# Softmax over the chunks split into parts beside three dense octets, second-stage quads three steps later

## The chip, the cores and the metric

The kernel runs on one core of one Trainium2 chip. The metric is the device time of the whole program in microseconds, from a median of runs.

## What is computed

Two graph layers with residual and layer norm over x, 100,000 nodes by 128 features in float32, with 25,000 edges sorted by destination. Cut to what matters:

```python
# layer 0: softmax of the edges' scores within each destination, weighted sum of gathered rows
gathered = x[src]; scores = gathered @ W0
w = exp(scores - segment_max(scores, dst)[dst])
w_norm = w / max(segment_sum(w, dst), 1e-20)[dst]
x = layernorm(x + segment_sum(w_norm[:, None] * gathered, dst))
# layer 1: filters from edge_weight through W1, W2; a product of messages per destination; W3
bf = ssp(ssp(exp(-128 * (weight[:, None] - muk) ** 2) @ W1 + b1) @ W2 + b2)
msg = x[src] * edge_attr * bf * smooth_cutoff(weight)[:, None]
out = layernorm(x + ssp(segment_prod(msg, dst) @ W3 + b3))
```

## The kernel before, in words

Most nodes have no edge, so the kernel does the whole chain for all rows as if they had none ("dense" work) and redoes the rows that have edges. Rows go through in 98 octets (NO) of 8 x 128 rows; edges in 49 quads (NQ) of 4 x 128 edges.

Stage A runs steps 0 to 99. In each, SP loads an octet three steps ahead, VectorE takes the row statistics two ahead (`dense_stats`, L541) and computes variances and a scale (`second_variance` L681 and L684, `second_scale` L688), TensorE fills two banks of octet i with identity products (`fill`, L1250, L1251) and adds correction terms to octet i-1 (`add_terms`, L1267), ScalarE takes the square sums of octet i from the banks (L1095) and evacuates octet i-2 from its two banks with the scale (`dense_out`, L1119). The banks come in two pairs, so a fill of octet i waits until octet i-2 is evacuated, bank by bank (`o_ready`). Every other step does a pair's first variance and a three-way split of the statistics, with which TensorE makes transposes (L1257).

Beside this, steps 0 to 48 (`step_a1`) find the source's position for a quad (L723, L1278, L733) and its scores (L745). Steps 49 on (`step_a2`) handle the second stage: in step 49+q VectorE weights quad q (`weigh`, L849) and TensorE transposes it (L1328); a step later VectorE scans it (`running_sum`, L844) and TensorE transposes it back (L1337); a step later VectorE adds the node rows (`node_sums`, L858) and SP stores the sum to `node_rows` (L401). Its scan needs a broadcast row of `decay_flat`, loaded by SP two steps ahead at most.

Between the two loops stands the softmax over chunks: the scores are laid out as 98 chunks of 256, scanned for a running maximum in each chunk, joined over chunks by a carry (a 1 x 98 row that TensorE lays out and VectorE scans), exponentiated by ScalarE (L1143, L1144), summed in the same manner, divided, and brought back as weights `bw` and the decay (L788 to L830). VectorE, TensorE and ScalarE do this with nothing else in between; the semaphores `soft_dve`, `soft_pe` and `soft_act` tie them.

The order of work on each engine is written out by hand: TensorE, ScalarE and SP loop over steps, VectorE's stage is unrolled. An engine's queue is worked in the order in which the code issues it.

When all octets and sums are stored, stage B (`step_b`, 53 steps) gathers the updated rows, does layer 1 for each quad, and scatters the final rows with GpSimd's indirect DMAs.

Of the kernel before, what the change touches and what calls it, by code (L numbers as in the profile page):

```python
# [4 lines left out]
P = 128  # L5
OCT = 8
QUAD = 4
QE = QUAD * P
EPS = 1e-5
BIG = 1e37  # L10
SKIP = 1 << 20
# [84 lines left out]
def gnn_kernel(nc, x, src_tiles, dst_tiles, next_tiles, weight_tiles, src_flat, dst_flat, weight_flat, attr,  # L96
# [20 lines left out]
    with ctx:  # L117
# [202 lines left out]
        A2 = (NQ, a2lo, max(a2lo, (NO - 4) // 4 * 4), NO + 2)  # L320
# [7 lines left out]
        def _(sp):  # L328
# [54 lines left out]
            def step_a2(i, k, r):  # L383
# [3 lines left out]
                q, s, h = back(q, s, h, NQ)  # L387
# [7 lines left out]
                q, s, h = back(n, s, h, NQ)  # L395
# [10 lines left out]
            sweep4(sp, *A1, step_a1)  # L406
            sp.wait_ge(cont_ready, 1)
# [5 lines left out]
            sweep4(sp, *A2, step_a2)  # L413
# [102 lines left out]
        def _(dve):  # L516
# [252 lines left out]
            for j in range(QUAD):  # L769
                use_found(NQ - 1, j)  # L770


            dve.wait_ge(c_found, QUAD * NQ)
            dve.wait_ge(c_score, QUAD * NQ)
            dve.wait_ge(find_used, 2 * NQ)
            ch.add(v.scalar_tensor_tensor(tmp_t[:, :], tile1[:, :], float(P), hit[:, :], ALU.mult, ALU.add))
            ch.add(v.tensor_scalar(src_code[:, :], hit[:, :], 0.0, float(SKIP), ALU.is_equal, ALU.mult))
            ch.settle()
            ch.link(v.scalar_tensor_tensor(row_idx[:, :], tmp_t[:, :], -float(P + 1), src_code[:, :], ALU.add, ALU.add))
            v.sem_inc(rows_found, 1)  # L780


            soft = Chain(dve, soft_dve, 0)
            soft.begin(0)
            v.sem_inc(soft_dve, 1)
            soft.n = 1
            dve.wait_ge(soft_pe, 2)
            soft.link(v.tensor_copy(score_c[:, :], E0[0:H, 0:256]))  # L788
            soft.link(v.tensor_tensor_scan(max_c[:, 1:257], pen_c[:, :], score_c[:, :], -BIG, ALU.add, ALU.max))
            assert soft.n == 3  # L790
            dve.wait_ge(soft_pe, 4)
            soft.add(v.tensor_copy(rowbuf[:, :], E1[0:1, 0:2 * P]))
            soft.link(v.memset(carry_row[:, 0:1], -BIG))
            soft.link(v.tensor_tensor_scan(carry_row[0:1, 1:H + 1], rowbuf[0:1, P:P + H], rowbuf[0:1, 0:H], -BIG,
                                           ALU.add, ALU.max))
            assert soft.n == 6
            dve.wait_ge(soft_pe, 5)
            soft.link(v.tensor_copy(max_c[:, 0:1], E2[0:H, 0:1]))
            soft.link(v.tensor_tensor_scan(max_c[:, 1:257], pen_c[:, :], score_c[:, :], max_c[:, 0:1], ALU.add,
                                           ALU.max))  # L800
            soft.add(v.tensor_tensor(da_c[:, :], max_c[:, 0:256], pen_c[:, :], ALU.add))
            soft.add(v.tensor_tensor(db_c[:, :], score_c[:, :], max_c[:, 1:257], ALU.subtract))
            soft.settle()
# [12 lines left out]
            assert soft.n == 16
            dve.wait_ge(soft_pe, 8)
            soft.link(v.tensor_copy(carry_c[:, :], E2[0:H, 0:1]))
            soft.link(v.tensor_tensor_scan(den_c[:, :], decay_c[:, :], bw_c[:, :], carry_c[:, :], ALU.mult, ALU.add))
            soft.add(v.tensor_scalar(da_c[:, :], den_c[:, :], 1e-20, None, ALU.max))  # L820
            soft.link(v.tensor_tensor(den_c[:, :], den_c[:, :], bw_c[:, :], ALU.subtract))
            soft.link(v.reciprocal(da_c[:, :], da_c[:, :]))
            soft.add(v.tensor_tensor(bw_c[:, :], bw_c[:, :], da_c[:, :], ALU.mult))
            soft.link(v.tensor_tensor(decay_c[:, :], den_c[:, :], da_c[:, :], ALU.mult))
            v.sem_inc(decay_ready, 1)
            assert soft.n == 23

            dve.wait_ge(soft_pe, 10)
            for g in range(2):
                soft.add(v.tensor_copy(bw[:, g:NT:2], E0[:, g * H:(g + 1) * H]))  # L830
            soft.settle()
            v.sem_inc(sums_ready, 1)
# [28 lines left out]
            def step_a2(i, s, h):  # L861
# [21 lines left out]
                def weighted(n):  # L883
                    if live(qw, NQ):
                        weigh(qw, sw)
# [525 lines left out]
```

## Time and profile before

| | |
|---|---|
| median of 3 runs | 1149.96 us (1149.63 to 1150.77) |
| the profiled execution's own time | 1149.28 us |
| its span, first to last instruction | 1147.5 us |
| busy in the span | VectorE 1072.6 us (93%), ScalarE 974.2 (85%), GpSimd 805.9 (70%), TensorE matmuls 688.6 (60%) |
| steps 0 to 48, end of the search | until 302.3 us |
| softmax over the chunks | until 321.5 us |
| steps 49 to 99 | until 584.5 us |
| stage B | from 588.2 us on |

Times in the trace are microseconds from the span's start. An engine's idle time is only of weight where others wait for it. The granted clock is TensorE's: 1.00 is 2.4 GHz, 0.50 is 1.2 GHz.

### The profile page before, as it was taken

How to read it: one execution, taken by the hardware profiler on the slowest of the kernel's cores; microseconds unless marked ns; L12 is line 12 of the kernel's file. 1: busy time of each engine (PE TensorE's matmuls, PEld its weight loads, DVE VectorE, ACT ScalarE, POOL GpSimd, SP SyncE). 2: the span in 40 equal slices, each digit the busy share in tenths (PEclk: the TensorE clock that was granted, in tenths of full speed). 3: DMA queues.
4: the chain of work that ended last, by engine and by line, in shares of the span. 5: the costliest groups of instructions: out<-in, count | busy, mean ns of one | idle time of the engine just before them, and what ended most of it. 6: DMA issues, size and time to landing. Idle time of an engine off the chain costs nothing.

```text
span 1147.5 us, 21377 instructions
## 1 busy us (share of the span) xinstructions
PE 688.6 (60%) x2844; PEld 364.3 (32%) x2913; DVE 1072.6 (93%) x4731; ACT 974.2 (85%) x3781; POOL 805.9 (70%) x788
## 2 busy tenths in 40 slices
PE   0577777777467777777826555555555555555550
PEld 0333333333233333333313332332332332233230
DVE  8999999999889999999938999999999999999993
ACT  1599999999579999999947998998998899899882
POOL 6777767777747777777037677777777777777644
PEclk9999999999789999999966668668767767866875
DMA  6588888888479999999853443443544444354320
GB/s 175 161 272 285 285 270 271 291 279 256 146 240 345 335 342 342 337 344 342 284 163 101 118 116 104 131 127 114 126 138 117 122 138 127 113 136 133 118 78 29
DMA packets 160924, 228.08 MB, mean 199 GB/s; under 512 B 22496, under 2 KB 103104, under 8 KB 160854
## 3 DMA queue, kind: packets, MB, share of 16 engines
q1 hardware_dynamic: 135766, 191.14, 50.8%
q0 software_dynamic: 25088, 36.32, 12.5%
q14 instruction: 64, 0.52, 0.2%
q8 instruction: 6, 0.10, 0.0%
HBM read 165.39 MB, written 77.09 MB: 211 GB/s over the span
## 4 chain that ended last, share of the span: by engine, by line
POOL 30%; DVE 23%; ACT 21%; issue 20%; PE 3%; DMA 1%; SPq 1%; ACTq 1%; DVEq 0%; POOLq 0%; another core or an unknown queue 0%
POOL out_dram L506 17%; POOL gathered L463 13%; ACT work L1119 9%; ACT ajunk L1095 8%; DVE work L541 6%; DVE junk L733 4%; DVE junk L745 2%; DVE work L723 2%; PE bank L1250 1%; ACT work L1086 1%; ACT work L1085 1%; ACT work L1102 1%; DVE work L844 0%; DVE tile L737 0%; DVE work L681 0%
## 5 line engine op out<-in xcount | busy, mean ns | idle before, releaser
L1250 PE MATMUL bank<-work,ident 128*128 128x512 f32 x392 | 219.3, 642 | 105.2 <-ACT work L1119 90.6
L463 POOL DMA_INDIRECT gathered<-node_rows,row_idx x196 | 206.0, 1051 | 104.2 <-issue 60.7
L506 POOL DMA_INDIRECT out_dram<-work,out_idx x196 | 197.8, 1009 | 85.9 <-issue 57.3
L463 POOL DMA_INDIRECT gathered<-in_x,src_i x196 | 204.4, 1043 | 68.0 <-issue 60.9
L463 POOL DMA_INDIRECT work<-in_x,out_idx x196 | 197.4, 1007 | 75.1 <-issue 53.7
L1352 PE MATMUL bank<-work,w2s 128*128 128x512 f32 x98 | 100.7, 1131 | 212.0 <-DVE work L1013 212.0
L1119 ACT ACTIVATE work<-bank,work 128x128 f32<-128x128 f32 x784 | 221.1, 417 | 2.3 <-DVE work L688 0.4
L1095 ACT ACTIVATE ajunk<-bank 128x128 f32<-128x128 f32 x784 | 204.0, 290 | 21.4 <-ACT work L1086 12.0
L1095 ACT ACTIVATION_READ_ACCUMULATOR ajunk<-bank 128x1 f32 x784 | 173.6, 221 | 0.0
L541 DVE BATCH_NORM_STATS2 work<-work 128x6 f32<-128x128 f32 x784 | 172.1, 279 | 0.1
L1250 PEld LDWEIGHTS bank<-work,ident 128*128 128x128 f32 x392 | 63.5, 192 | 168.4 <-ACT work L1119 95.1
L1165 ACT ACTIVATE work<-work,ones 128x512 f32<-128x512 f32 x147 | 105.8, 720 | 1.7
L1356 PE MATMUL bank<-work,w1s 128*128 128x512 f32 x98 | 91.1, 1034 | 17.8 <-ACT work L1214 17.8
L1352 PEld LDWEIGHTS bank<-work,w2s 128*128 128x128 f32 x98 | 23.8, 302 | 225.1 <-DVE work L1013 126.5
L1163 ACT ACTIVATE work<-work 128x512 f32<-128x512 f32 x147 | 91.6, 623 | 1.7
L1363 PEld LDWEIGHTS bank<-w3s,work 128*128 128x128 f32 x392 | 73.7, 262 | 34.2 <-issue 30.7
L1221 ACT ACTIVATE work<-work 128x128 f32<-128x128 f32 x196 | 80.0, 479 | 1.8 <-DVE work L1048 1.8
L1363 PE MATMUL bank<-w3s,work 128*128 128x128 f32 x392 | 69.1, 336 | 8.3 <-DVE work L991 4.6
L1002 DVE BATCH_NORM_STATS2 work<-gathered 128x6 f32<-128x128 f32 x196 | 54.8, 279 | 13.7 <-DMA gathered<-node_rows,row_idx 13.7
L733 DVE SCALAR_TENSOR_TENSOR junk<-bank,src_code,iota 128x128 f32<-128x128 f32 x196 | 63.4, 343 | 0.0
L991 DVE TENSOR_TENSOR_SCAN work<-work 128x512 f32<-128x512 f32 x49 | 62.5, 1275 | 0.0
L844 DVE TENSOR_TENSOR_SCAN work<-work,bank 128x512 f32<-128x512 f32 x49 | 62.0, 1266 | 0.0
(206 smaller groups left out, 1802.2 us busy)
## 6 DMA issues: line engine op xcount, KB each, us to landing
work<-in_x SPq DMA_DIRECT2D x98, 512.0 KB
out_dram<-work SPq DMA_DIRECT2D x97, 512.0 KB
work<-decay_flat SPq DMA_DIRECT2D x49, 256.0 KB
node_rows<-work SPq DMA_DIRECT2D x49, 256.0 KB, 4.7
work<-in_weight_flat SPq DMA_DIRECT2D x49, 256.0 KB, 4.3
work<-cont_flat SPq DMA_DIRECT2D x49, 256.0 KB, 3.8
work<-in_attr SPq DMA_DIRECT2D x48, 256.0 KB, 2.9
gathered<-node_rows SPq DMA_DIRECT2D x47, 256.0 KB, 3.0
```

The source lines that it names most:

```text
L463: nc.gpsimd.indirect_dma_start(dst, None, table, bass.IndirectOffsetOnAxis(ap=idx[:, t:t + 1], axis=0), bounds_check=bound, oob_is_err=Fal ...
L506: nc.gpsimd.indirect_dma_start(out, bass.IndirectOffsetOnAxis(ap=out_idx[:, t:t + 1], axis=0), o[s][:, j, :], None, bounds_check=last_node ...
L541: ins = v.bn_stats(st[i // 2 % 2][:, i % 2 * OCT + j, :], xo[i % 4][:, j, :])
L733: cf.add(v.scalar_tensor_tensor(junk[:, j % 2, :], codes, src_code[:, bass.ds(QUAD * q + j, 1)], iota[:, :], ALU.is_equal, ALU.mult, accum ...
L1095: qs_c.add(a(ajunk[:, j % 2, :], D[s][j // QUAD][:, (j % QUAD) * P:(j % QUAD + 1) * P], ACT.Square, accum_out=qsum[s][:, j:j + 1]))
L1119: ins = a(oo[s][:, j, :], D[s][b][:, (j % QUAD) * P:(j % QUAD + 1) * P], ACT.Copy, scale=scale[s][:, j:j + 1])
L1163: chain.add(a(l, l, ACT.Exp, scale=-1.0))
L1165: chain.add(a(l, l, ACT.Ln, bias=one))
L1250: mm(D[s][b][:, :], ident[:, :], xo[k][:, QUAD * b:QUAD * (b + 1), :], start=True, stop=False)
L1352: mm(Z2[qs][:, :], w2[:, :], h1, start=True, stop=True).then_inc(z2_done, 1)
L1356: mm(Z1[s][:, :], w1[:, :], e0, start=True, stop=True).then_inc(z1_done, 1)
L1363: ins = mm(Z3[qs][:, j * P:(j + 1) * P], prod[qs][:, j * P:(j + 1) * P], w3[:, :], start=False, stop=(j == QUAD - 1))
```

## The change: what it does

The softmax on VectorE becomes a function of eight parts, that on TensorE one of six. Of VectorE's, parts 0 to 2 run inside step 49, parts 3 and 4 (which waits for ScalarE) in step 50 and parts 5 to 7 in step 51; TensorE runs two parts in each of the steps 49, 50 and 51, the first behind the fills, the second behind the correction terms and the transposes of the statistics. ScalarE's two exponentials move into step 50, behind the second evacuation. The last search results (part 0) stand in step 49 too. Quad q is weighted in step 52+q (`EDGES = NQ + 3`), and everything that follows for it comes three steps later as well, so stage A gets three steps more at its end, with quads alone. SP stores `decay_flat` behind its step 51.

```diff
+        FREE = 3
+        EDGES = NQ + FREE
-        A2 = (NQ, a2lo, max(a2lo, (NO - 4) // 4 * 4), NO + 2)
+        A2 = (NQ, a2lo, max(a2lo, (NO - 4) // 4 * 4), NO + 2 + FREE)
...
             sweep4(sp, *A1, step_a1)
+            for i in range(NQ, EDGES):
+                step_a2(i, i % 4, i // 4)
             sp.wait_ge(cont_ready, 1)
...
-            sweep4(sp, *A2, step_a2)
+            sweep4(sp, EDGES, *A2[1:], step_a2)
...
+            def softmax(part):
+
+                if part == 0:
+                    for j in range(QUAD):
+                        use_found(NQ - 1, j)
...
+                if part == 3:
+                    dve.wait_ge(soft_pe, 5)
+                    soft.link(v.tensor_copy(max_c[:, 0:1], E2[0:H, 0:1]))
...
-                qw, sw, hw = back(i, s, h, NQ)
+                qw, sw, hw = back(i, s, h, EDGES)
...
                 def beside_split(n):
+                    if i < EDGES and n in (0, 2) and (i, n) != (NQ + 1, 2):
+                        softmax((1, 4, 6)[i - NQ] + n // 2)
...
                 def weighted(n):
                     if live(qw, NQ):
                         weigh(qw, sw)
+                    elif i < EDGES:
+                        softmax((0, 3, 5)[i - NQ])
...
-            straight(NQ, NO + 2, step_a2)
+            straight(NQ, NO + 2 + FREE, step_a2)
...
+            def softmax_weights():
+                act.wait_ge(soft_dve, 11)
+                a(decay_c[:, :], da_c[:, :], ACT.Exp).then_inc(soft_act, 1)
+                a(bw_c[:, :], db_c[:, :], ACT.Exp).then_inc(soft_act, 1)
...
                 if live(n, NO):
                     dense_out(n, s, h, 1)
+                if softmax:
+                    softmax_weights()
...
             def step_a2(i, k, r):
+                if isinstance(i, int) and i < EDGES:
+                    fill(i, k, r)
+                    softmax(2 * (i - NQ))
+                    add_terms(i - 1, (k - 1) % 4, r + (k - 1) // 4)
+                    if k % 2 == 0:
+                        transpose_stats(2 * r + k // 2, k // 2)
+                    softmax(2 * (i - NQ) + 1)
+                    return
```

Three places of the order follow, in pieces. First TensorE before, from the last search product of step 48 over the whole softmax to the fill of octet 49 (`bank5` to `bank7` hold the softmax, `bank2` and `bank3` octet 49).

```order
L1278 MATMUL bank6<-work 128x129 x7
L1304 MATMUL bank5<-ident,score 98x128 [waits soft_dve]
L1305 MATMUL bank5<-ident,score 98x128
L1307 MATMUL bank6<-ident,max_c 1x98 [waits soft_dve]
L1308 MATMUL bank6<-ident,pass_c 1x98
L1310 MATMUL bank7<-ones,carry_row 98x1 [waits soft_dve]
L1312 MATMUL bank6<-ident,den_c 1x98 [waits soft_dve]
L1313 MATMUL bank6<-ident,da_c 1x98
L1315 MATMUL bank7<-ones,carry_row 98x1 [waits soft_dve]
L1318 MATMUL bank5<-ident,bw_c 128x98 [waits soft_dve]
L1318 MATMUL bank5<-ident,bw_c 128x98
L1250 MATMUL bank2<-work,ident 128x512 [waits o_ready_0,x_in_1]
```

Now TensorE after, from the end of step 49 through step 50.

```order
L1331 MATMUL bank6<-ident,max_c 1x98 [waits soft_dve]
L1332 MATMUL bank6<-ident,pass_c 1x98
L1270 MATMUL bank0<-work,ident 128x512 [waits o_ready_0,x_in_2]
L1271 MATMUL bank0<-c3,ones_bf 128x512
L1270 MATMUL bank1<-work,ident 128x512 [waits o_ready_1]
L1271 MATMUL bank1<-c3,ones_bf 128x512
L1335 MATMUL bank7<-ones,carry_row 98x1 [waits soft_dve]
L1287 MATMUL bank2<-rhs_sel,work 128x512 [waits c_qsum,stat_copied]
L1287 MATMUL bank3<-rhs_sel,work 128x512
L1277 MATMUL bank4<-ident_bf,work 128x128 [waits stat_copied,c_split]
L1277 MATMUL bank4<-ident_bf,work 128x128
L1338 MATMUL bank6<-ident,den_c 1x98 [waits soft_dve]
```

The carry product (L1310, now L1335) stood directly behind its inputs; it now stands behind the two fills of octet 50, each of which waits for an evacuation (`o_ready`).

VectorE before, from the row indices to the step-49 scale, over the first softmax rows:

```order
L779 SCALAR_TENSOR_TENSOR row_idx<-tmp_t,src_code 128x196 [waits setup_dve]
L788 COPY score_c<-bank5 98x256 [waits setup_dve,soft_pe]
L789 SCALAR_TENSOR_TENSOR max_c<-pen_c,score_c 98x256 [waits soft_dve]
L792 COPY rowbuf<-bank6 1x256 [waits soft_pe,soft_dve]
L793 MEMSET carry_row 1x1
L794 SCALAR_TENSOR_TENSOR carry_row<-rowbuf 1x98 [waits soft_dve]
```

And VectorE after, from the row indices to the scale of octet 48 (L693) that ScalarE's next evacuation waits for:

```order
L788 SCALAR_TENSOR_TENSOR row_idx<-tmp_t,src_code 128x196 [waits setup_dve]
L689 TENSOR_TENSOR work<-work 128x8 [waits setup_dve,c_var2]
L794 COPY score_c<-bank5 98x256 [waits soft_pe]
L795 SCALAR_TENSOR_TENSOR max_c<-pen_c,score_c 98x256 [waits soft_dve]
L546 BN_STATS work<-work 128x6 [waits x_in_3,soft_dve]
L546 BN_STATS work<-work 128x6
L799 COPY rowbuf<-bank6 1x256 [waits soft_pe]
L800 MEMSET carry_row 1x1
L801 SCALAR_TENSOR_TENSOR carry_row<-rowbuf 1x98 [waits soft_dve]
```

Dense statistics (L546) now stand between the softmax rows, and the octet's own variance rows (L689, later L693) stand behind softmax rows that wait for TensorE.

Last, VectorE's end of stage A, before (from the last weighting on):

```order
L849 TENSOR_TENSOR work<-gathered,bw 128x512 [waits bx_T]
L684 TENSOR_TENSOR work<-work 128x8 [waits c_var2]
L858 TENSOR_TENSOR work<-bank7,work 128x512 [waits u_stored_0,xd_in_1,r_T]
L688 TENSOR_TENSOR work<-work 128x8 [waits c_r2]
L844 SCALAR_TENSOR_TENSOR work<-work,bank6 128x512 [waits r_T,scan_done,bx_T,arow_in_1]
L681 TENSOR_TENSOR work<-work 128x8 [waits c_qsum,c_split]
L684 TENSOR_TENSOR work<-work 128x8 [waits c_var2]
L858 TENSOR_TENSOR work<-bank7,work 128x512 [waits u_stored_1,xd_in_2,r_T]
L688 TENSOR_TENSOR work<-work 128x8 [waits c_r2]
L844 SCALAR_TENSOR_TENSOR work<-work,bank5 128x512 [waits r_T,scan_done,bx_T,arow_in_0]
L858 TENSOR_TENSOR work<-bank7,work 128x512 [waits u_stored_0,xd_in_3,r_T]
```

and after, from the last dense row (L693, the scale of octet 97) on:

```order
L693 TENSOR_TENSOR work<-work 128x8 [waits c_r2]
L854 SCALAR_TENSOR_TENSOR work<-work,bank6 128x512 [waits r_T,scan_done,bx_T,arow_in_1]
L859 TENSOR_TENSOR work<-gathered,bw 128x512 [waits bx_T]
L868 TENSOR_TENSOR work<-bank7,work 128x512 [waits u_stored_1,xd_in_0,r_T]
L854 SCALAR_TENSOR_TENSOR work<-work,bank5 128x512 [waits r_T,scan_done,bx_T,arow_in_0]
L859 TENSOR_TENSOR work<-gathered,bw 128x512 [waits bx_T]
L868 TENSOR_TENSOR work<-bank7,work 128x512 [waits u_stored_0,xd_in_1,r_T]
L854 SCALAR_TENSOR_TENSOR work<-work,bank6 128x512 [waits r_T,scan_done,bx_T,arow_in_1]
L868 TENSOR_TENSOR work<-bank7,work 128x512 [waits u_stored_1,xd_in_2,r_T]
L854 SCALAR_TENSOR_TENSOR work<-work,bank5 128x512 [waits r_T,scan_done,bx_T,arow_in_0]
L868 TENSOR_TENSOR work<-bank7,work 128x512 [waits u_stored_0,xd_in_3,r_T]
```

Behind the last dense row there stood one scan and one sum; there now stand four of each.

## Rows read from the trace of the kernel before

**Rows 1.** Windows: the stretch, its length, busy us per engine, granted clock, DMA

```profile
302.28:321.50 19.22, 4.57 (x18) 2.53 (x19) 12.74 (x40) 2.78 (x10) 14.96 (x15) 0.54 0.13 34
...
321.50:571.40 249.90, 192.02 (x776) 94.97 (x795) 235.92 (x944) 237.88 (x1318) 160.94 (x162) 0.99 0.97 331
```

**Rows 2.** Timeline of VectorE over the softmax: start, duration, row, idle before

```profile
302.28 0.34 DVE L733 SCALAR_TENSOR_TENSOR junk<-bank,src_code,iota 128x128 f32<-128x128 f32 x1
...
304.29 0.36 DVE L779 SCALAR_TENSOR_TENSOR row_idx<-tmp_t,src_code 128x196 int32<-128x196 f32 x1
305.57 0.42 DVE L788 COPY score_c<-bank 98x256 f32<-98x256 f32 x1 [0.92 <-PE bank L1305]
...
307.71 0.41 DVE L792 COPY rowbuf<-bank 1x256 f32<-1x256 f32 x1 [0.98 <-PE bank L1308]
...
309.18 0.16 DVE L798 COPY max_c<-bank 98x1 f32<-98x1 f32 x1 [0.65 <-PE bank L1310]
...
312.24 0.69 DVE L808 TENSOR_TENSOR_SCAN den_c<-decay_c,bw_c 98x256 f32<-98x256 f32 x1 [0.86 <-ACT bw_c L1144]
...
315.95 0.16 DVE L818 COPY carry_c<-bank 98x1 f32<-98x1 f32 x1 [0.64 <-PE bank L1315]
...
320.82 0.43 DVE L830 COPY bw<-bank 128x98 f32<-128x98 f32 x2 [0.68 <-PE bank L1318]
321.47 0.17 DVE L681 TENSOR_TENSOR work<-work 128x8 f32<-128x8 f32 x1 [0.22 <-DVE bw L830]
321.55 0.69 DVE L849 TENSOR_TENSOR work<-gathered,bw 128x512 f32<-128x512 f32 x1
...
324.74 0.17 DVE L565 SCALAR_TENSOR_TENSOR work<-work 128x16 f32<-128x16 f32 x1
...
336.56 0.16 DVE L681 TENSOR_TENSOR work<-work 128x8 f32<-128x8 f32 x1
```

**Rows 3.** Timeline of ScalarE: last copy, exponential, first evacuation of step 52

```profile
301.43 0.40 ACT L1111 ACTIVATE work<-bank 128x256 bf16<-128x256 f32 x1
311.41 0.42 ACT L1143 ACTIVATE decay_c<-da_c 98x256 f32<-98x256 f32 x1 [9.59 <-DVE da_c L804]
...
336.15 1.16 ACT L1119 ACTIVATE work<-bank,work 128x128 f32<-128x128 f32 x4
```

**Rows 4.** Timeline of TensorE: fills at low and full clock, transposes, terms

```profile
320.57 1.96 PE L1250 MATMUL bank<-work,ident 128*128 128x512 f32 x2
...
322.75 1.85 PE L1250 MATMUL bank<-work,ident 128*128 128x512 f32 x2
...
325.09 0.60 PE L1328 MATMUL bank<-ident,work 128*128 128x128 f32 x4
...
328.69 1.12 PE L1250 MATMUL bank<-work,ident 128*128 128x512 f32 x2 [0.41 <-ACT work L1119]
...
329.86 0.60 PE L1267 MATMUL bank<-rhs_sel,work 128*128 128x512 bf16 x2
```

**Rows 5.** Windows, columns as in rows 1: the granted clock around pauses

```profile
302.00:304.00 2.00, 0.00 (x0) 0.00 (x0) 1.86 (x15) 0.00 (x0) 1.70 (x2) 0.98 0.10 26
304.00:306.00 2.00, 0.67 (x2) 0.26 (x2) 1.04 (x4) 0.00 (x0) 1.39 (x3) 0.50 0.08 17
...
580.00:584.00 4.00, 0.66 (x4) 0.42 (x4) 1.83 (x4) 3.60 (x15) 0.00 (x0) 0.98 0.49 174
```

**Rows 6.** Timelines of VectorE and ScalarE at the end of stage A

```profile
581.79 1.28 DVE L844 TENSOR_TENSOR_SCAN work<-work,bank 128x512 f32<-128x512 f32 x1
583.82 0.69 DVE L858 TENSOR_TENSOR work<-bank,work 128x512 f32<-128x512 f32 x1 [0.75 <-PE bank L1337]
...
581.95 2.17 ACT L1119 ACTIVATE work<-bank,work 128x128 f32<-128x128 f32 x8 [0.37 <-DVE work L688]
```

**Rows 7.** DMA issues: count, size, median us from issue to landing

```profile
node_rows<-work SPq DMA_DIRECT2D x49, 256.0 KB, 4.7
...
work<-cont_flat SPq DMA_DIRECT2D x49, 256.0 KB, 3.8
```

More of the change, by code:

```diff
@@ L386, in step_a2 @@
                 q, s, h = at(i, k, r, 0)
-                q, s, h = back(q, s, h, NQ)
+                q, s, h = back(q, s, h, EDGES)
                 if live(q, NQ):
@@ L394, in step_a2 @@
                     store_dense(n, s, h)
-                q, s, h = back(n, s, h, NQ)
+                q, s, h = back(n, s, h, EDGES)
                 if live(q, NQ):
@@ L768, in _ @@
             straight(0, NQ, step_a1)
[L769 to L779, printed above, removed]
@@ L862, in step_a2 @@
                 k, ks, kh = back(i, s, h, 1)
-                qr, sr, hr = back(i, s, h, NQ + 1)
-                qn, sn, hn_ = back(i, s, h, NQ + 2)
-                qw, sw, hw = back(i, s, h, NQ)
+                qr, sr, hr = back(i, s, h, EDGES + 1)
+                qn, sn, hn_ = back(i, s, h, EDGES + 2)
+                qw, sw, hw = back(i, s, h, EDGES)
                 def rows(*tiles):
@@ L1302, in _ @@
             eh, e1_ = ident[0:H, 0:H], ones[0:1, 0:1]
-            pe.wait_ge(soft_dve, 1)
-            nc.tensor.transpose(E0[0:H, 0:P], score[:, 0:NT:2], ident[:, :]).then_inc(soft_pe, 1)
-            nc.tensor.transpose(E0[0:H, P:2 * P], score[:, 1:NT:2], ident[:, :]).then_inc(soft_pe, 1)
-            pe.wait_ge(soft_dve, 3)
-            mm(E1[0:1, 0:H], max_c[:, 256:257], eh, start=True, stop=True).then_inc(soft_pe, 1)
-            mm(E1[0:1, P:P + H], pass_c[:, 1:2], eh, start=True, stop=True).then_inc(soft_pe, 1)
@@ L1316, in _, with softmax @@
-            pe.wait_ge(soft_dve, 23)
-            for g in range(2):
-                nc.tensor.transpose(E0[:, g * H:(g + 1) * H], bw_c[:, g * P:(g + 1) * P], eh).then_inc(soft_pe, 1)
-            def step_a2(i, k, r):
+            def softmax(part):
+                if part == 0:
+                    pe.wait_ge(soft_dve, 1)
+                    nc.tensor.transpose(E0[0:H, 0:P], score[:, 0:NT:2], ident[:, :]).then_inc(soft_pe, 1)
+                    nc.tensor.transpose(E0[0:H, P:2 * P], score[:, 1:NT:2], ident[:, :]).then_inc(soft_pe, 1)
+                if part == 1:
+                    pe.wait_ge(soft_dve, 3)
+                    mm(E1[0:1, 0:H], max_c[:, 256:257], eh, start=True, stop=True).then_inc(soft_pe, 1)
+                    mm(E1[0:1, P:P + H], pass_c[:, 1:2], eh, start=True, stop=True).then_inc(soft_pe, 1)
+                if part == 2:
+                    pe.wait_ge(soft_dve, 6)
+                    mm(E2[0:H, 0:1], carry_row[0:1, 0:H], e1_, start=True, stop=True).then_inc(soft_pe, 1)
+                if part == 3:
+                    pe.wait_ge(soft_dve, 13)
+                    mm(E1[0:1, 0:H], den_c[:, 255:256], eh, start=True, stop=True).then_inc(soft_pe, 1)
+                    mm(E1[0:1, P:P + H], da_c[:, 255:256], eh, start=True, stop=True).then_inc(soft_pe, 1)
+                if part == 4:
+                    pe.wait_ge(soft_dve, 16)
+                    mm(E2[0:H, 0:1], carry_row[0:1, 0:H], e1_, start=True, stop=True).then_inc(soft_pe, 1)
+                if part == 5:
+                    pe.wait_ge(soft_dve, 23)
+                    for g in range(2):
+                        nc.tensor.transpose(E0[:, g * H:(g + 1) * H], bw_c[:, g * P:(g + 1) * P], eh).then_inc(soft_pe, 1)
@@ L1321, in step_a2 @@
+            def step_a2(i, k, r):
+                if isinstance(i, int) and i < EDGES:
[6 more added lines that the diff above has]
+                    return
                 dense_step(i, k, r)
                 j, s, h = at(i, k, r, 0)
-                q, qs, qh = back(j, s, h, NQ)
+                q, qs, qh = back(j, s, h, EDGES)
@@ L1331, in step_a2 @@
                     transpose_stats(2 * r + k // 2, k // 2)
-                q, qs, qh = back(i, s, h, NQ + 1)
+                q, qs, qh = back(i, s, h, EDGES + 1)
                 if live(q, NQ):
```

122 lines of the change are left out of this document (63 added, 59 removed).

## The prediction, made before the changed kernel ran

> **What bounds the kernel now.** I read the page first, then busy time by stretches, then the timelines of VectorE, ScalarE and TensorE around the softmax, and last the end of stage A. Stage A has 98 dense octets. Steps 0 to 48 carry the search and the scores, steps 49 to 97 the quads of the second stage; between them stands the softmax over the chunks. In that gap, 302.28 to 321.50 us, ScalarE is busy 2.78 of 19.22 us and TensorE 4.57 [rows 1]: the dense work stands still. In the stretch behind it (321.5 to 571.4) ScalarE is busy 237.88 of 249.90 us and VectorE 235.92 [rows 1]. ScalarE sets the pace there, and some 47 steps in it make 5.3 us a step. So time can be won only in the gap, and it can be lost where quads run with no dense octet beside them, at the end of stage A. Stage B behind it starts when all stores have landed; it isn't touched and shifts as a block.
>
> **What the gap costs now.** VectorE does the last search results and the row indices from 302.28 to 304.65, then the softmax until 321.47 [rows 2]. Step 49 starts at 321.47 and step 52 at 336.56 (its first row, L681) [rows 2]. ScalarE's first evacuation of step 52 is at 336.15 [rows 3]. These are the marks to beat.
>
> **The new three steps, worked through.** No instruction is added or dropped; steps 49 to 51 hold the dense work of an octet each plus two or three softmax parts. VectorE's work: dense step 49 runs 321.47 to 324.91 with one weighting of 0.6 in it [rows 2], so about 2.8 us a step, 8.5 for three. The softmax with the 2.4 us ahead of it runs 302.28 to 321.47, 19.2 us, less its waits of 0.92, 0.98, 0.65, 0.86, 0.64, 0.68 [rows 2] and another of 0.97 like the second (L812): 13.5 us. Together 22.0 us. Were nothing waited for, step 52 would start at 324.3 instead of 336.56. But the parts are tied to TensorE and ScalarE in program order, and there the waits come back:
>
> Step 49. ScalarE finishes the old step's copy at 301.83 [rows 3] and evacuates octet 47 in 1.05 us a bank, banks free at 302.8 and 303.9. TensorE's fill of octet 49 takes 1.17 us a bank at full clock (328.69 to 329.86) [rows 4] and ends at 305.2; only behind it come the score transposes. VectorE has its row indices at 304.75 and gets the scores at 305.95 (0.70 after the transposes start): 1.1 us of wait. Copy and scan to 307.1; two statistics; the carry row at 308.1 (0.98 after the scan); the step ends at 311.3. ScalarE needs VectorE's scale of octet 48, which now stands behind parts 0 to 2, at 310.0; it has waited since 307.75.
>
> Step 50. The carry product (softmax part 2 on TensorE) stands behind both fills of octet 50, and the second fill needs bank 1 of octet 48, which ScalarE frees at 312.95 (1.0 us, then 0.65 for the pair's deviations, then 1.0 from 310.05). So the product starts at 314.2, and VectorE, free since 311.4, goes on at 314.8: 3.4 us of wait. The part takes 2.2 us (309.18 to 311.38, 0.86 ahead of 312.24); ScalarE has its exponentials at 317.04, after 4 us idle; VectorE goes on 0.83 later, 317.87 [rows 2, 3], scans for 1.3, finishes the split and statistics in 2.3, and ends the step at 321.4.
>
> Step 51. The split's transposes at 321.1 come before the next two carry products, so VectorE waits to 322.3; the second carry product stands behind the fills of octet 51, whose banks are free at 322.8 and 323.9. At full clock it answers at 325.7 (wait 2.4). Then 4.2 us to the decay (315.95 to 320.14, 0.68 ahead of 320.82) [rows 2], the weights, six statistics and the variance: step 52 starts at 333.55 on VectorE, and ScalarE evacuates octet 50 from 332.3. Against 336.15 that is a lead of 3.85 us.
>
> **The clock takes most of this back.** TensorE had no work in 302 to 304; its granted clock was 0.98 there and 0.50 (1.2 GHz) in 304 to 306 [rows 5], and two fills at that level start 2.2 us apart (320.57, 322.75) instead of 1.17 [rows 4]. In the schedule above TensorE does nothing from 315.3 to 321.1. So I put the fills of octets 51 and 52 at the low level: the carry product of step 51 answers at 327.9 (2.2 later), and octet 52's squares lose 0.9. Ahead of step 50's fills the gap is 3.5 us. The rows leave both open: after a pause from before 302 the clock had fallen by 304, yet the stretch 580 to 584, with 0.66 us of work near its end, still had 0.98 [rows 5]. I take full clock there; 1.0 us more if not. The small products run at full clock in step 49, not at 0.50 as before: 0.25 back. Lead: 3.85 - 2.2 - 0.9 + 0.25 = **1.0 us**; bounds 3.9 (full throughout) and -0.2.
>
> From step 52 on, ScalarE has the same 46 octets in front of it as before. Steps 52 to 54 lack part of the quads' VectorE work, but ScalarE sets the pace there: nothing gained. The octets end one microsecond earlier.
>
> A rule against the change: TensorE takes matmuls in program order. The row: the first weighting started at 321.55 and took 0.69 [rows 2], so its quad could be transposed from 322.3 on, but TensorE began the transposes at 325.09 [rows 4], behind a fill and the terms that stand ahead of them in its program. The Trainium skill (PSUM — Partial Sum Buffer, Engine vs sequencer instructions) says that matmuls start and complete in program order and only weight loads may run ahead. By that rule the carry products can't pass the fills, as in my sum; without it the lead would be near that of the first rival.
>
> **The end of stage A.** Before, step 98 scans the last quad (581.79), step 99 sums it (583.82, until 584.5), and its store goes right behind; the last octet is evacuated until 584.12 [rows 6]. Both strands end together. Now, when the octets are done, the scan in step 98 is that of quad 45, and three rounds more follow: scan, transposes, sum, with the next weighting inside the wait. One round is 583.82 - 581.79 + 0.61 = 2.64 us [rows 6], three 7.9. What hid these three quads before was ScalarE's dense work; there is none beside them now. VectorE is all that is queued, and everybody waits for it. The decay row of quad 48 is issued by SP after the scan of quad 46 and is wanted 4.1 us later; a broadcast of that size lands in 3.8 us [rows 7] after an issue of 0.35: 0.1 to 0.5 late. I take **8.3 us**. Bounds: 7.5 with the weighting and waits perfectly laid, 9.8 if a store's landing of 4.7 us [rows 7], which the sum two rounds later waits for, or the low clock holds each round by another 0.5.
>
> SP's queue: the decay store now stands behind SP's step 51, and with its landing delays the load of octet 55 to about 334. It is wanted after 340. GpSimd's gathers from quad 9 on wait for the first sum, now three steps later, and have nine buffers in hand at the end. Both at nothing.
>
> **Sum.** -1.0 + 8.3 = +7.3 us. The profiled execution took 1149.28 us (span 1147.5); 1149.28 + 7.3 = **1156.6 us**. It lies 0.7 below the median of the runs shown, 1149.96, which is inside their scatter.
>
> **Rivals.** (A) *The parts hide.* If the two carry products are answered without waiting for fills, because ScalarE frees banks sooner than I lay it out, some 6 us of wait (3.4 and 2.4, and the clock stays up) go: lead about 10, sum -10 + 8.3 = -1.7, **1147.6**; half of it gives 1151 to 1152. For it: VectorE's work is only 22.0 us. Against it: each bank waits for a scale that VectorE computes behind the parts. It decides at a lead of 10.6: beyond that the kernel is faster by over 0.2%. (B) *The end is free.* If the octets finished last anyway, the rounds would hide: -1.0, **1148.3**. Against it: both strands ended within 0.4 us of each other [rows 6]. (C) *The end costs more.* Rounds held by landings of the decay rows and of the stores, and no lead: +0.2 + 9.8 = +10, **1159.3**, up to 1161 if loads come late after the decay store. (D) *Faster drains.* Without dense work on its queues a round of 2.0 us and full clock throughout: 6.0 - 3.9 = +2.1, **1151.4**. Nothing in [rows 6] shows such a round: VectorE alone needs 1.2 + 0.6, and the transposes between them 0.8.
>
> **Chances.** Forecast (1153 to 1159) 0.66; A 0.14 (half of it past the bound); B 0.03; C 0.12; D 0.05. Under 0.2% (2.3 us) this kernel's measurement can't tell a change. Faster: half of A and little of the rest, 0.08; same: the rest of A, B, D, 0.13; slower 0.79. The range 1151 to 1161 leaves out A's far half, B and what lies beyond C.
>
> **What would show it.** In the profile after: step 52's first VectorE row at about 335.7 (333.5 to 336.8), with VectorE waiting some 3.4 us on TensorE ahead of the max carry copy and 2.4 to 4.6 ahead of the denominator's; ScalarE idle about 4 us ahead of its exponentials; granted clock at 0.5 in part of 316 to 340; the last octet's evacuation ending near 583; the last sum near 592 in four sums 2.6 to 3 us apart; stage B as long as before. Wrong, if step 52 starts before 328, if the rounds take under 2.2 us, or if stage B changes its length.

## The result and the profile after

| | median | range | runs |
|---|---|---|---|
| before | 1149.80 us | 1148.46 to 1150.77 | 4 |
| after | 1159.05 us | 1156.88 to 1159.80 | 4 |

The ratio is 1.008, with a 95% interval of 1.0068 to 1.0092: 9.25 us slower, where 7.3 were forecast. The profiled execution took 1158.85 us, its span is 1157.1.

To compare kernels whose rows have moved I use the same marks in every trace: the start of VectorE's first row of a dense step, and SP's first load of stage B.

| stretch | before | after | difference | forecast |
|---|---|---|---|---|
| start to step 48 | 296.77 | 296.76 | 0.0 | 0 |
| step 48 to 54 (the gap) | 50.48 | 50.60 | +0.1 | -1.0 |
| step 54 to 98 | 231.95 | 232.93 | +1.0 | 0 |
| step 98 to stage B | 9.02 | 17.46 | +8.4 | +8.3 |
| stage B to the end | 559.28 | 559.35 | +0.1 | 0 |

**The gap.** TensorE and ScalarE do now have work in it. The windows of after (the stretch, its length, busy us of TensorE's matmuls and weight loads, VectorE, ScalarE and GpSimd, the granted clock, the DMA share, GB/s):

```profile
302.28:321.50 19.22, 8.84 (x26) 3.36 (x26) 13.31 (x64) 10.01 (x54) 14.72 (x15) 0.81 0.50 150
308.00:310.00 2.00, 0.00 (x0) 0.00 (x0) 1.90 (x11) 0.86 (x6) 1.43 (x2) 1.00 0.39 128
310.00:312.00 2.00, 1.49 (x2) 0.54 (x3) 0.53 (x4) 1.97 (x9) 1.55 (x2) 0.66 0.17 38
312.00:314.00 2.00, 2.00 (x4) 0.81 (x3) 0.00 (x0) 0.07 (x1) 1.53 (x2) 0.50 0.64 241
331.00:332.00 1.00, 0.00 (x0) 0.00 (x0) 0.96 (x3) 0.00 (x0) 0.00 (x0) 0.55 0.00 0
336.00:338.00 2.00, 2.00 (x3) 0.78 (x4) 1.97 (x11) 1.81 (x9) 0.00 (x0) 0.50 0.76 299
584.00:588.00 4.00, 2.65 (x11) 2.26 (x12) 3.22 (x5) 1.23 (x5) 0.00 (x0) 0.50 0.91 262
```

Over the stretch of [rows 1] ScalarE's busy time rises from 2.78 to 10.01 us and TensorE's from 4.57 to 8.84, while VectorE's hardly moves. Yet the gap is not shorter. What VectorE waits for shows in its timeline after (start, duration, row, in brackets the idle time before it and what ended it), the rows that answer to [rows 2]:

```profile
305.61 0.42 DVE L794 COPY score_c<-bank 98x256 f32<-98x256 f32 x1 [0.30 <-PE bank L1328]
...
314.89 0.16 DVE L806 COPY max_c<-bank 98x1 f32<-98x1 f32 x1 [4.29 <-PE bank L1335]
...
317.88 0.69 DVE L816 TENSOR_TENSOR_SCAN den_c<-decay_c,bw_c 98x256 f32<-98x256 f32 x1 [0.37 <-ACT bw_c L1140]
...
328.17 0.16 DVE L828 COPY carry_c<-bank 98x1 f32<-98x1 f32 x1 [4.65 <-PE bank L1342]
...
335.82 0.16 DVE L686 TENSOR_TENSOR work<-work 128x8 f32<-128x8 f32 x1
...
341.80 0.17 DVE L686 TENSOR_TENSOR work<-work 128x8 f32<-128x8 f32 x1 [2.57 <-ACT ajunk L1109]
```

The two carry copies waited 0.65 and 0.64 us before; they wait 4.29 and 4.65 now. TensorE's timeline says for what (L1346 brings back the weights; the last two rows are octet 52's fills):

```profile
310.51 1.94 PE L1270 MATMUL bank<-work,ident 128*128 128x512 f32 x2 [3.20 <-ACT work L1133]
312.25 0.63 PE L1271 MATMUL bank<-c,ones_bf 128*128 128x512 bf16 x1
312.68 1.70 PE L1270 MATMUL bank<-work,ident 128*128 128x512 f32 x2
...
314.53 0.33 PE L1335 MATMUL bank<-ones,carry_row 1*98 1x1 f32 x2
...
332.41 0.59 PE L1346 MATMUL bank<-ident,bw_c 98*128 98x98 f32 x2 [3.75 <-DVE decay_c L834]
335.92 2.04 PE L1270 MATMUL bank<-work,ident 128*128 128x512 f32 x2 [2.92 <-ACT work L1133]
338.18 1.91 PE L1270 MATMUL bank<-work,ident 128*128 128x512 f32 x2
```

The carry product of 0.33 us (L1335) stands behind two fills that start 2.2 us apart: behind a pause of 3.20 us the granted clock is 0.50 (e6 below has the same fills at full clock, 1.6 us apart). Octet 52's fills run at 0.50 too. The clock had fallen between 331 and 332, in the pause of 3.75 us ahead of L1346, and it was still low behind the next, of 2.92 us. ScalarE stands still 5.06 us ahead of its exponentials, and the lead that it has at step 52 (334.63 against 336.15 in [rows 3]) is gone a step later:

```profile
309.23 1.14 ACT L1133 ACTIVATE work<-bank,work 128x128 f32<-128x128 f32 x4 [1.14 <-issue]
...
317.13 0.42 ACT L1139 ACTIVATE decay_c<-da_c 98x256 f32<-98x256 f32 x1 [5.06 <-DVE da_c L812]
...
334.63 1.14 ACT L1133 ACTIVATE work<-bank,work 128x128 f32<-128x128 f32 x4 [5.58 <-issue]
```

**The end of stage A.** VectorE after, consecutive rows but for the scans' and weightings' repetitions:

```profile
582.89 1.28 DVE L854 TENSOR_TENSOR_SCAN work<-work,bank 128x512 f32<-128x512 f32 x1
584.09 0.67 DVE L859 TENSOR_TENSOR work<-gathered,bw 128x512 f32<-128x512 f32 x1
585.38 0.69 DVE L868 TENSOR_TENSOR work<-bank,work 128x512 f32<-128x512 f32 x1 [0.63 <-PE bank L1373]
585.99 1.27 DVE L854 TENSOR_TENSOR_SCAN work<-work,bank 128x512 f32<-128x512 f32 x1
...
588.47 0.69 DVE L868 TENSOR_TENSOR work<-bank,work 128x512 f32<-128x512 f32 x1 [0.62 <-PE bank L1373]
...
591.55 0.69 DVE L868 TENSOR_TENSOR work<-bank,work 128x512 f32<-128x512 f32 x1 [1.21 <-PE bank L1373]
...
594.64 0.69 DVE L868 TENSOR_TENSOR work<-bank,work 128x512 f32<-128x512 f32 x1 [1.21 <-PE bank L1373]
```

Four sums stand where [rows 6] had one, 3.09 us apart, each waiting for TensorE's transposes, which take 1.11 us at a granted clock of 0.50 (0.60 in [rows 4]). The last store is issued at 595.36 and stage B's first load at 597.75, 2.39 us later:

```profile
597.75 0.35 SPq L428 DMA_DIRECT2D work<-in_weight_flat  x1
```

### The profile page after: what moved, and what is told of

The parts are those of the page before. It is cut to its first block, busy times and chain, and to the rows that moved or that the text cites. A ratio compares the mean times of both kernels' runs of the same rounds, so it can differ in the third digit from the quotient of the medians.

```text
span 1157.1 us, 21406 instructions
## 1 busy us (share of the span) xinstructions
PE 699.2 (60%) x2873; PEld 367.8 (32%) x2913; DVE 1073.8 (93%) x4731; ACT 975.7 (84%) x3781; POOL 805.5 (70%) x788
## 4 chain that ended last, share of the span: by engine, by line
POOL 30%; DVE 25%; issue 21%; ACT 18%; PE 3%; DMA 2%; SPq 1%; ACTq 0%; DVEq 0%; POOLq 0%
POOL out_dram L511 17%; POOL gathered L468 13%; ACT work L1133 8%; DVE work L546 7%; ACT ajunk L1109 6%; DVE junk L738 4%; DVE junk L750 3%; DVE work L728 2%; PE bank L1270 2%; DMA node_rows<-work 1%; ACT work L1100 1%; ACT work L1099 1%; DVE work L854 1%; DVE work L686 1%; DVE tile L742 0%
## 5 line engine op out<-in xcount | busy, mean ns | idle before, releaser
L1133 ACT ACTIVATE work<-bank,work 128x128 f32<-128x128 f32 x784 | 221.7, 417 | 9.0 <-issue 6.7
L546 DVE BATCH_NORM_STATS2 work<-work 128x6 f32<-128x128 f32 x784 | 172.1, 278 | 0.4
```

What stands on the lines that cost most here:

```text
L546: ins = v.bn_stats(st[i // 2 % 2][:, i % 2 * OCT + j, :], xo[i % 4][:, j, :])
L1133: ins = a(oo[s][:, j, :], D[s][b][:, (j % QUAD) * P:(j % QUAD + 1) * P], ACT.Copy, scale=scale[s][:, j:j + 1])
```

## The experiments

Theory: the carry products behind the fills cost the gap what it should have brought (F), the late quads are paid bare at the end (T), and the low clock adds to both (K). Each run names its rivals in its expectation. The same marks for all kernels, in us; the medians are compared with runs of before on the same chip:

| kernel | 48 to 54 | 54 to 98 | 98 to B | median | before beside it | ratio, 95% |
|---|---|---|---|---|---|---|
| before | 50.48 | 231.95 | 9.02 | | | |
| after | 50.60 | 232.93 | 17.46 | 1159.05 | 1149.80 | 1.0068 to 1.0092 |
| e1, late quads alone | 52.35 | 232.44 | 17.46 | 1160.95 | 1148.93 | 1.0083 to 1.0117 |
| e2, carry first | 40.46 | 232.90 | 17.46 | 1147.38 | 1148.93 | 0.9978 to 0.9998 |
| e3, scan first | 51.59 | 232.91 | 17.11 | 1158.81 | 1148.93 | 1.0068 to 1.0101 |
| e4, e2 with e3 | 41.25 | 232.43 | 17.31 | 1148.30 | 1148.93 | 0.9983 to 1.0002 |
| e5, e4 with rows early | 41.23 | 232.91 | 14.96 | 1146.21 | 1149.52 | 0.9964 to 0.9983 |
| e6, clock up in the gap | 44.86 | 232.43 | 16.99 | 1153.66 | 1149.52 | 1.0022 to 1.0041 |
| e7, clock up at the end | 50.47 | 232.41 | 16.01 | 1156.87 | 1149.52 | 1.0049 to 1.0080 |
| e8, e5 with e7 | 41.05 | 232.90 | 14.30 | 1145.84 | 1149.52 | 0.9948 to 0.9975 |
| e9, e8 with e6's kind | 39.00 | 232.89 | 15.18 | 1144.38 | 1149.63 | 0.9939 to 0.9967 |
| e10, before, clock up | 50.23 | 232.45 | 9.04 | 1149.72 | 1149.63 | 0.9990 to 1.0008 |

The marks are from one profiled execution each. The code of the gap is the same in after, e3 and e7, which gave 50.60, 51.59 and 50.47: a difference of under 1 us in the first column alone shows nothing.

### e1: the late quads alone

On the kernel before: the softmax stays whole, and everything of the quads comes three steps later.

```diff
-        A2 = (NQ, a2lo, max(a2lo, (NO - 4) // 4 * 4), NO + 2)
+        EDGES = NQ + 3
+        A2 = (NQ, a2lo, max(a2lo, (NO - 4) // 4 * 4), NO + 5)
-                qw, sw, hw = back(i, s, h, NQ)
+                qw, sw, hw = back(i, s, h, EDGES)
...
-            straight(NQ, NO + 2, step_a2)
+            straight(NQ, NO + 5, step_a2)
```

> The kernel before with only the delay of the quads: the softmax stands alone between the two loops as before, every quad comes three steps later. Theory (three late quads are paid bare at the end of stage A, about 3.09 us a round as in the changed kernel's trace, plus 0.5 on the first): +9.8 us over the kernel before, so 1159 to 1160 us; the sums at the end 3.1 us apart. Rival (steps without quads run faster and give the time back, or the end hides the rounds): +0 to +4 us. If the rival holds, the changed kernel's loss comes from the gap and not from the end.

Measured: 12.0 us slower than before, more than the 9.8 us expected, with an end of stage A of 17.46 us as in after. T holds, and it is independent of how the softmax is laid. Nothing comes back for it: steps 49 to 51, which now have no quads, took 15.19 us instead of 15.09. The gap took 1.87 us more in all, 0.75 of it in step 52, where one of octet 52's fills ran at the low clock (2.07 us at 341.87). In its profiled run the first stage, which the edit doesn't touch, was already 2.0 us late. The marks behind it give +1.9, +0.5 and +8.4, 10.8 in all, which lies in the interval (9.5 to 13.4 us).

### e2: the carry products ahead of the fills

On the changed kernel, two lines of TensorE's program change places in steps 50 and 51:

```diff
-                    fill(i, k, r)
-                    softmax(2 * (i - NQ))
+                    if i == NQ:
+                        fill(i, k, r)
+                        softmax(0)
+                    else:
+                        softmax(2 * (i - NQ))
+                        fill(i, k, r)
```

> The changed kernel with one edit on TensorE: in steps 50 and 51 the softmax part comes ahead of the fills instead of behind them. Theory (carry products wait behind fills, which wait for ScalarE): VectorE's waits of 4.29 and 4.65 us ahead of the two carry copies fall under 1 us, step 52 starts near 327.5 instead of 335.8, total 1159.05 - 8 = 1151 (1149.5 to 1152.5). Rival 1 (VectorE's own work and the clock make the steps long, order matters little): 1157 to 1159. Rival 2 (the gain is lost again by the end of stage A, because the end waits for something else such as GpSimd's gathers): step 52 early, total still above 1155.

VectorE's carry copies in e2, the second and fourth rows of after's timeline above:

```profile
310.13 0.15 DVE L806 COPY max_c<-bank 98x1 f32<-98x1 f32 x1
...
318.34 0.16 DVE L828 COPY carry_c<-bank 98x1 f32<-98x1 f32 x1 [0.22 <-PE bank L1342]
```

The waits of 4.29 and 4.65 us are 0 and 0.22. Step 52 starts at 325.85 instead of 335.82, and by the medians, each against before beside it, e2 is 10.8 us ahead of after. F holds, and it was worth more than expected (1147.38 us, below the 1149.5 to 1152.5 given) and more than the 8.7 us of these two waits: the wait between them, for the denominators' row, fell from 0.89 to 0.23 us as well. The gap of 40.46 pays almost exactly for the late quads: against before the interval ends at 0.9998, so faster by 0.02 to 0.22%.

### e3 and e4: scan ahead of sum in the end's steps

On after (e3) and on e2 (e4), VectorE takes the sum behind the scan, so that the scan doesn't wait for transposes:

```diff
-                        if live(qn, NQ):
+                        if live(qn, NQ) and i <= NO:
                             node_sums(qn, sn, hn_)
...
                     scan(1)
+                    if live(qn, NQ) and i > NO:
+                        node_sums(qn, sn, hn_)
```

> The changed kernel with one edit on VectorE: in the four steps behind the last octet (99 on) the scan comes ahead of the previous quad's sum, so that the scan covers the transposes that the sum waits for. Theory (the rounds are a chain scan, transposes, sum on VectorE): rounds of about 2.4 instead of 3.09 us, total 1 to 2.5 us less, 1156.5 to 1158. Rival (the rounds are held by the landing of the decay rows or of the stores): no change, 1159.

> Both edits of the two kernels before this one. If gap and end are separate terms, the savings add: 1159.05 - 8 - 1.8 = 1149.2 (1147.5 to 1151), about the time of the kernel before. If they aren't separate, less than the sum.

VectorE in e3:

```profile
585.09 1.27 DVE L854 TENSOR_TENSOR_SCAN work<-work,bank 128x512 f32<-128x512 f32 x1
...
588.50 1.28 DVE L854 TENSOR_TENSOR_SCAN work<-work,bank 128x512 f32<-128x512 f32 x1 [0.97 <-DMA work<-decay_flat]
...
591.56 1.28 DVE L854 TENSOR_TENSOR_SCAN work<-work,bank 128x512 f32<-128x512 f32 x1 [1.20 <-DMA work<-decay_flat]
```

The theory for e3 fell. Of its end only 0.35 us is won: the wait for TensorE is exchanged for one for the decay rows, 0.97 and 1.20 us. SP issues a row when the scan of two quads before has freed its buffer, and the landing then holds the round at the same 3.1 us. Two limits lay on top of each other, and taking one away showed the other. e4's 1148.30 us lies in the range given for it, but by luck: the new order brought it nothing (e2 alone has 1147.38), and e2's edit had brought more than the 8 us put in.

### e5: the last two decay rows early

On e4. At the end the buffers of the input octets `xo` stand empty; SP loads the decay rows of quads 47 and 48 into them at steps 95 and 96:

```diff
+                if isinstance(i, int) and NO <= i + 3 < NO + 2:
+                    wait_past(sp, bn_done, i)
+                    wait_past(sp, d_filled[1], i)
+                    sp.dma_start(xo[(i + 3) % 4][:, 0:QUAD, :].rearrange("p a b -> p (a b)"),
+                                 decay_flat[bass.ds((i + 3 - NO + NQ - 2) * QE, QE)].partition_broadcast(P)
+                                 ).then_inc(x_in[(i + 3) % 4], 16)
```

> Both edits of e4 plus early decay rows: the rows of quads 47 and 48 go into two octet buffers that are free by then, and are issued in steps 95 and 96 instead of behind the scans of quads 45 and 46. Theory now (in e3 and e4 the last two scans waited 0.97 to 1.35 us for those rows, which took back what the new order of scan and sum saved): no scan waits for a row, the last four sums come 2.4 us and less apart, stage B starts 15 us behind the start of step 98 instead of 17.3, total 1148.3 - 2.4 = 1146 (1145 to 1147). Rival (the store of each sum or TensorE's transposes are the next limit right behind): 1147.5 to 1148.5.

The end takes 14.96 us instead of 17.31, and the sums stand closer. VectorE in e5 (sum, scan, sum, scan, sum, and the last sum):

```profile
576.89 0.67 DVE L883 TENSOR_TENSOR work<-bank,work 128x512 f32<-128x512 f32 x1
...
578.08 1.27 DVE L869 TENSOR_TENSOR_SCAN work<-work,bank 128x512 f32<-128x512 f32 x1
579.27 0.66 DVE L883 TENSOR_TENSOR work<-bank,work 128x512 f32<-128x512 f32 x1
579.85 1.27 DVE L869 TENSOR_TENSOR_SCAN work<-work,bank 128x512 f32<-128x512 f32 x1
581.20 0.69 DVE L883 TENSOR_TENSOR work<-bank,work 128x512 f32<-128x512 f32 x1
...
583.16 0.69 DVE L883 TENSOR_TENSOR work<-bank,work 128x512 f32<-128x512 f32 x1 [1.27 <-PE bank L1394]
```

They are 2.4, 1.9 and 2.0 us apart, where they were 3.09. So the row's landing did bind e3 and e4. With it gone VectorE's own rows fill the first two of these distances; in the last, VectorE waits 1.27 us for TensorE, whose last transposes (1.09 us at 582.04) stand behind the sum before. e5 is 0.17 to 0.36% faster than before.

### e6 and e7: the clock kept up

TensorE does products that nobody reads in its pauses: of 256 columns in the gap (24, 40, 26 and 20 of them), of 512 ahead of the quads' transposes at the end (4 a step). Nothing waits for them but what stands behind them on TensorE.

```diff
+                    if i == NQ + 1:
+                        pe.wait_ge(soft_dve, 7)
+                        busy(40)
+                    if i == NQ + 2:
+                        pe.wait_ge(soft_dve, 17)
+                        busy(26)
```

```diff
+                if isinstance(i, int) and i >= NO:
+                    pe.wait_ge(stat_copied, NO // 2)
+                    for n_ in range(4):
+                        mm(psT[:, :], ones_bf[:, :], c3[:, :, :], start=True, stop=True)
```

> The changed kernel with 110 small extra products on TensorE, whose results nothing reads, in its four pauses in steps 49 to 51. Theory (the low clock lengthens the fills of octets 50, 51 and 52 and delays the carry products): granted clock near 1.00 in 308 to 342, waits ahead of the carry copies 3.2 to 3.7 us instead of 4.29 and 2.2 to 2.8 instead of 4.65, step 54 starts 3 to 5 us earlier, total 1154.5 to 1156.5. Rival (the clock doesn't matter, the fills end late because the banks are freed late): unchanged, 1158.5 to 1159.5. If the clock stays low in spite of the products, this run decides nothing.

> The changed kernel with four extra products on TensorE in each step from 98 on. Theory (a round of 3.09 us instead of the 2.64 forecast is the four transposes at 1.2 GHz, 1.11 instead of 0.66 us, so 0.45 each): clock up, rounds 2.65 to 2.75, total -1.5 (1157 to 1158). Rival (rounds held by the decay rows' landing, as e3 showed once the chain was shorter): rounds stay near 3 us with the scan waiting for a DMA, total 1158.5 to 1159.5.

The windows of e6, columns as above, of a stretch in which after had 0.50 and of one in step 51:

```profile
312.00:314.00 2.00, 1.92 (x7) 0.82 (x8) 0.24 (x2) 0.03 (x1) 1.57 (x2) 1.00 0.65 243
322.00:324.00 2.00, 2.00 (x6) 0.74 (x6) 0.00 (x0) 1.88 (x12) 0.23 (x1) 1.00 0.33 109
```

and VectorE's carry copies there:

```profile
313.72 0.16 DVE L806 COPY max_c<-bank 98x1 f32<-98x1 f32 x1 [3.15 <-PE bank L1335]
...
324.58 0.16 DVE L828 COPY carry_c<-bank 98x1 f32<-98x1 f32 x1 [2.76 <-PE bank L1342]
```

At full clock the waits are 3.15 and 2.76 us; my sum had 3.4 for the first, and 2.4 for the second at full clock. The gap shrinks by 5.7 us. The medians, each against before beside it, give 5.1 us. That prices K in the gap, and splits the two waits: 1.1 and 1.9 us of them are clock, the rest is the place behind the fills. ScalarE shows it too: from its evacuation in step 52 to that in step 53 are 7.66 us in after, 5.55 in e6 and 5.50 in before. In the end of stage A, where e6 has after's code, the clock happened to fall later, and the first transposes took 0.65 us instead of 1.12: hence 16.99 instead of 17.46.

At the end, in e7, three of the four sums:

```profile
583.63 0.69 DVE L868 TENSOR_TENSOR work<-bank,work 128x512 f32<-128x512 f32 x1 [0.16 <-PE bank L1377]
...
586.26 0.69 DVE L868 TENSOR_TENSOR work<-bank,work 128x512 f32<-128x512 f32 x1 [0.17 <-PE bank L1377]
...
589.16 0.69 DVE L868 TENSOR_TENSOR work<-bank,work 128x512 f32<-128x512 f32 x1 [1.03 <-DMA node_rows<-work]
```

The first round takes 2.63 us (2.64 was forecast), and then another wait comes up: the sum's buffer is still being stored, 1.03 us. The three distances between the sums are 2.63, 2.90 and 2.73 us. The end is shorter by 1.45 us: 1.00 in these rounds, where three shorter transposes alone would give 1.35, and 0.46 ahead of the first sum, whose transposes are shorter too.

### e8 and e9: everything together

e8 is e5 with e7's products. e9 adds products in the gap (18 at the end of step 49, 12 behind the terms of step 50, 18 at the end of step 51).

> e5 with the extra products of e7. If TensorE's transposes at the low clock limit the last rounds of e5, another 0.5 to 1 us less than e5; if VectorE's own work does (weighting, scan and sum are 2.4 us together), the same as e5.

> e8 with 48 small extra products on TensorE, unread, in the pauses of steps 49 to 51. If the low clock is the last of what holds the fills of octets 51 and 52 there (e2's step 53 still waits 2.57 us for octet 52's square sums), 1 to 2 us less than e8: 1144.3 (1143.5 to 1145.5). If not, the same as e8, 1145.8.

e8's end of stage A is 0.66 us shorter than e5's, but the medians, 1146.21 and 1145.84, can hardly be told apart, and the 0.5 to 1 us expected is not shown. In e9 the gap takes 39.00 us, 11.5 less than before, and the kernel 1144.38 us: 0.33 to 0.61% faster than before, the fastest of all that ran. With the carry first, the products are worth about 2 us in the gap, against 5.7 without. Its end took 15.18 us, 0.9 more than e8's with the same code there. The traces say why: in e9 the clock was at 0.58 and 0.57 between 572 and 576, the four extra products of step 99 took 1.91 us instead of 1.03 and the transposes behind them 1.06 instead of 0.60, and the scan that needs them waited 0.78 us (at 575.85). So the extra products did not hold the clock up in every run.

### e10: the kernel before with its clock kept up

The undivided softmax with the same products in TensorE's pauses, 101 in all, of them 30 ahead of the transposes for the second carry and 30 ahead of those for the weights.

> The kernel before with about 100 small extra products on TensorE, unread, in the pauses of its softmax, the control to e6 and e9. If the low clock costs the undivided softmax too (fills of octets 49 and 50 at 1.2 GHz, 320.6 to 324.4), 1 to 3 us less than before: 1147.5. If the clock's price belongs to the divided form, no change. Either way it says how much of e9's lead over the kernel before is due to the division itself.

No gain: 1149.72 against 1149.63 us. The products held the clock at 1.00 until 316, but not behind it, as the windows of e10 show:

```profile
316.00:318.00 2.00, 1.79 (x11) 1.35 (x12) 1.90 (x5) 0.00 (x0) 1.69 (x2) 0.66 0.20 51
318.00:320.00 2.00, 2.00 (x11) 1.44 (x10) 1.97 (x3) 0.00 (x0) 1.39 (x3) 0.50 0.10 25
```

and that, once it had fallen, they got in the way of the weights' transposes, which VectorE awaited for 1.30 us instead of 0.68. The fill behind them ran at full clock again (1.05 us instead of the 1.96 of [rows 4]), the next at 327.00 not (2.05). So e10 does not price the clock for the undivided form. That the divided softmax is what wins in e9, and not the clock alone, is shown by e5, which has no extra product and is already 3.3 us faster than before.

## Why the prediction was right or wrong

The direction held, and the time was 2.4 us above the forecast and inside the range of 1151 to 1161; it lies at the upper edge of 1153 to 1159, to which the forecast gave its 0.66. In difference to before it was 9.25 us where 7.3 were forecast. The step that failed is the clock's share in octet 52, put at 0.9 us and 2.1 in the runs; the largest error inside a term, 1.35 us on the rounds at the end, was hidden by others of the opposite sign. By its steps:

- **Bare quads at the end, 8.3 us.** Measured 8.44, and e1 shows the same end without the rest of the change. But the terms inside differ. A round takes 3.09 us, not 2.64: the transposes run at a granted clock of 0.50 (1.11 us, with 0.60 in [rows 4]), and that was only in the upper bound. Three rounds are 1.35 more than 7.9, and the first sum comes 0.47 later behind the last dense step, for the same reason (its transposes take 1.12 us, 0.66 before). Against that, the landing is shorter: before, the last store went 0.39 us behind the last octet's own store, and stage B began 3.68 us after it (584.54 to 588.22); now it goes alone, and it is 2.39. And the 0.4 us that I had added for a late decay row are not there, since the round itself is longer. 9.26 + 0.47 - 1.29 = 8.44: that the sum is so near to 8.3 is luck. The row binds only when the rest is faster, as e3 shows.
- **Two waits on the carry products, 3.4 and 4.6 us.** Measured 4.29 and 4.65. The mechanism, and with it the price, is shown by e2. The Trainium skill (PSUM — Partial Sum Buffer, Engine vs sequencer instructions) has matmuls start and complete in program order, and the trace agrees: L1335 runs at 314.53, when the fills are through. The choice that [rows 5] left open, full clock for step 50's fills, went the wrong way: they ran 2.2 us apart. It cost little, since ScalarE began that octet's evacuation at 309.23 where I had 310.05, so the fills began sooner; and VectorE, free at 310.60 instead of 311.4, waited longer but went on at 314.89, for which I had 314.8.
- **Step 52 at 335.7.** Measured 335.82. Step 51 was forecast for 321.4 and began at 321.45, the scan for 317.87 and began at 317.88. So two misses cancelled: VectorE waited 0.30 us for the scores, and 0.24 just before for its own row indices, where I had 1.1; that made the early half of step 49 shorter, and the low clock took it back in step 50.
- **Octet 52 loses 0.9 to the clock.** This step failed. Both its fills ran at 0.50 (2.04 and 1.91 us), and VectorE waited 2.57 us for the square sums. ScalarE led by 1.52 us at step 52, where the forecast had 1.9 (3.85 - 2.2 + 0.25), and was 0.64 behind at step 53 (342.29 against 341.65): 2.2 us lost, of which e6, at full clock, gives 2.1 back (5.55 us between these two evacuations, 7.66 in after). The term was mis-sized by 1.2, and with the 0.4 missing at step 52 ScalarE's gain of 1.0 became a loss of 0.6; by VectorE's marks the gap lost 0.1.
- **From step 52 on nothing changes.** By VectorE's marks steps 54 to 98 took 1.0 us more. Half of it was lost before step 54, and the table books it too late. ScalarE's first evacuation there is 0.58 us later than before, VectorE's first row only 0.11, since it stood 0.82 us behind that evacuation in before and stands 0.35 behind it in after (the evacuations start at 346.43, L1119, and at 347.01, L1133). From here to the start of the last octet's evacuation ScalarE takes 235.52 us in before and 236.04 in after. All kernels lie at one of these two values: e1, e4, e6 and e7 at 235.5, e2, e3, e5, e8, e9 and e10 at 236.0. e4 and e5 differ only at the end, and e10 has the quads where before has them, so the other half is not shown to belong to the change. What chooses between the two values stays open.
- **Rivals.** A, the parts hide, did not come about by its own condition, but e2 makes it true by another: with the carry ahead of the fills the time is 1147.4, and the rival's price was 1147.6. C's gap came about (no lead), its end of 9.8 not; that its price of 1159.3 is the nearest to the measured time says nothing for its landings. B and D fell with e1 and with the rounds of 3.09 us; the round of 2.0 that D names exists in e5, where it took two edits. C's stores bound nothing in after; in e7 one did.
- **Signs.** The last octet's evacuation ended at 585.2, not near 583, and the last sum started at 594.64, not near 592: both are the missing lead and the longer rounds.
- **Stage B.** 559.35 us against 559.28: as forecast.

## What to carry to other kernels

When a serial chain is cut up and laid among the steps of an in-order engine, each of its small pieces inherits the waits of what stands ahead of it: put the 0.33 us product that the chain waits for ahead of the fill that waits for a buffer, and count, per piece, what its engine must have finished first. Work that is delayed to make room is paid bare at the end of the loop if nothing runs there: price the drain by its own round, in isolation and at the clock that it will have. When a round is shortened, measure for the next limit that lies just beneath (here the transposes, the broadcast row, the store of two rounds before: taking one away brought up a wait of about 1 us for the next).

## What the runs showed of the hardware

- The granted clock fell to 0.66 and 0.50 in e10 between 316 and 320 us, while TensorE had matmuls in 1.79 and 2.00 of each 2.00 us; in e6, with products of the same kind in the pauses between larger fills, it stayed at 1.00 through the gap. Why the two differ was not settled. In e7 and e8 four products a step held it at the end, in e9 the same ones did not (0.58 and 0.57 between 572 and 576).
- In after the clock was low behind a pause of 3.20 us (step 50) and fell again in pauses of 5.92 us (step 51) and 3.75 us (ahead of L1346). In e2 step 50's first fill ran at 0.50 (2.05 us at 310.12) behind a pause of 1.96 us, with one product of 0.33 us ahead of it. A fill then takes 0.9 to 1.0 us longer, and since ScalarE and VectorE both wait for its bank, the two of step 52 cost 2.1 us, not the time of one.
- Stage B starts when the last sum's store has landed. Its first load is 3.68 us behind that store's issue where the last octet's store went just ahead (before and e10), and 2.39 us where it did not (after). In before SP waited 2.5 us for the octet's store and 0.7 more for the sum's. No run varied this alone.
